# Edge sums of a graph network: the first eight groups scattered in pairs

## The chip, the cores and the metric

The kernel runs on one core of a Trainium2 chip. The metric is device time in microseconds of one execution, over a handful of runs. The core has five engines that run their own instruction streams and meet at semaphores: TensorE (PE, with its weight loads PEld), VectorE (DVE), ScalarE (ACT), GpSimd (POOL) and SyncE (SP), beside 16 DMA engines.

## The reference, cut to what matters

20000 nodes of 256 features, 5000 edges, sorted by destination. Four graph layers follow one another. The change lies in the first half of layer 0:

```python
h = relu(layernorm(x))
e = relu(edge_feat @ We1 + be1) @ We2 + be2       # 5000 x 256
msg = relu(h[src] + e)                            # 5000 x 256
out_h = segment_sum(msg, dst, num_segments=20000) # added per destination node
out = mlp((1 + eps) * h + out_h)                  # layer 0, then layers 1 to 3
```

## The kernel before, in words

`edge_sums` computes `out_h` into the DRAM array `agg0`. The edges are cut into 10 groups of GE = 500, each group into G = 4 tiles of TE = 125 edges, one edge to a partition. The loops are unrolled, so group t of the text is `t.g` in the code.

What happens to a group, by engine:

- GpSimd fetches the source rows `x[src]` with four indirect DMAs (`fetch`), up to 7 groups ahead (EARLY), into four buffers (RB = 4).
- TensorE computes the edge network: `into_hidden` (16 products), then `into_messages` (32 products of f32, 256 columns, into the PSUM banks `p_m[0]` and `p_m[1]`). VectorE adds the product to the normalised source row (`m_added`), ScalarE rectifies it.
- VectorE, in `targets`, compares the destinations of the group with each other. `same` says which edges share a destination, and is used twice. The counts in `in_block` and `in_group` say whether an edge has an earlier one of the same destination in its group; such an edge gets a put index beyond the array (`skip`), so only the first edge of a destination writes. And TensorE, in `add_up`, multiplies `same` with the messages, so that this first edge carries the sum of the group. ScalarE copies the sums into `rows`, again four buffers.
- GpSimd, in `add`, scatters the 500 rows with four indirect DMAs that add to `agg0`. An adding DMA reads its target and writes it back, and two groups may share a destination. So each group waits for the landing of the group before (`put`), the only order between scatters.

Beside this each group ranks its edges for later stages (`one_hots`, `rest`, `look_and_add`, `read`, `rank`): small products on TensorE between the large ones, and many short operations on VectorE.

The order on each engine is written out by hand. TensorE's body(t): `into_messages(t)`, `look_and_add(t+1, 0)`, `into_hidden(t+1)`, `add_up(t, 0)`, `look_and_add(t+1, 1)`, `add_up(t, 1)`. VectorE's body(t): `read` and `rank` of t, `one_hots(t+1, 0)`, `rest(t+1, 0)`, the additions `m_added` of t, then for t+1 `statistics`, `read`, `one_hots`, `rest`, `targets`, `rank`, `shift_rows`. `targets(t+1)` ends with a wait for the scatter of group t-3, which used the same put index buffer. GpSimd's queue holds seven fetches, the wait for the zeroing of `agg0` (five DMAs of 4 MB by SyncE, L597), and then `add(t)` and `fetch(t+7)` in turn. The stage ends with a barrier; `node_network` starts behind it.

Of the kernel before, what the change touches and what calls it, by code (L numbers as in the profile page):

```python
# [6 lines left out]
BF16 = mybir.dt.bfloat16  # L7
I32 = mybir.dt.int32
U16 = mybir.dt.uint16
ALU = mybir.AluOpType  # L10
# [10 lines left out]
G = 4  # L21
# [438 lines left out]
def edge_sums(nc, K, A, F, table, agg0):  # L460
# [15 lines left out]
    RB = 4  # L476
    EARLY = 7
    FIRST = 2 * GE
    with ExitStack() as ctx:
        def sb(name, shape, dt=F32):  # L480
            return ctx.enter_context(nc.sbuf_tensor(name, shape, dt))
# [43 lines left out]
        junk = sb("em_junk", [TE, S, G, BE], BF16)  # L525
        junk_g = sb("em_junk_g", [TE, BT, GE], BF16)
        in_group = sb("em_in_group", [TE, BT])
        skip = sb("em_skip", [TE, 2, G])
        put_idx = sb("em_put_idx", [TE, RB, G], I32)
        rows = sb("em_rows", [TE, RB, G, D])  # L530
# [44 lines left out]
        put_idx_ready = sem("put_idx_ready")  # L575
        s_mm = sem("s_mm")
        rows_ready = sem("rows_ready")
        passed = sem("passed")
        block = ctx.enter_context(nc.Block())
        steps = [Step(g // RB, g % RB, RB, NG) for g in range(NG)]  # L580

        @block.sync
        def _(sp):
# [22 lines left out]
        @block.gpsimd  # L606
        def _(pool):
            pool.memset(K["src_col"][:, NT:], 0)
            pool.memset(K["dst_col"][:, NT:], 0)
            pool.memset(before[:, :], 1.0).then_inc(masks_set, 1)  # L610
            pool.memset(above[:, :], 1.0).then_inc(masks_set, 1)
            pool.iota(iota_hi[:, :], [[1, NH]], base=0, channel_multiplier=0,
                      allow_small_or_imprecise_dtypes=True).then_inc(const_ready, 1)
            pool.iota(iota_lo[:, :], [[1, LO]], base=0, channel_multiplier=0,
                      allow_small_or_imprecise_dtypes=True).then_inc(const_ready, 1)
            pool.wait_ge(masks_set, 2)
            pool.affine_select(out=before[:, GE - TE:GE], in_=before[:, GE - TE:GE], compare_op=ALU.is_gt, fill=0.0,
                               base=0, pattern=[[-1, TE]], channel_multiplier=1).then_inc(const_ready, 1)
            pool.affine_select(out=above[:, :], in_=above[:, :], compare_op=ALU.is_gt, fill=0.0,
                               base=0, pattern=[[1, NH]], channel_multiplier=-1).then_inc(const_ready, 1)  # L620
            for b in range(RB):
                open_slot(pool, K, put[b], 16 * G)

            def fetch(t):
                b = t.slot(RB)
                pool.wait_ge(idx_ready, t.g + 1)
                if t.g >= RB:
                    pool.wait_ge(h_ready, t.g - RB + 1)
                pool.sem_inc(passed, 1)
                for j in range(G):  # L630
                    pool.indirect_dma_start(x[:, b, j, :], None, A["x"], IOA(idx[:, b, j:j + 1], 0),  # L631
                                            bounds_check=N - 1, oob_is_err=False).then_inc(x_in[b], 16)

            def add(t):
                b = t.slot(RB)
                pool.wait_ge(put_idx_ready, t.g + 1)
                pool.wait_ge(rows_ready, t.g * NB + NB + 1)
                if t.g >= 1:
                    last = t.ahead(-1)
                    pool.wait_ge(put[last.slot(RB)], (last.round(RB) + 1) * (16 * G))  # L640
                pool.sem_inc(passed, 1)
                for j in range(G):
                    pool.indirect_dma_start(agg0[:, :], IOA(put_idx[:, b, j:j + 1], 0), rows[:, b, j, :], None,  # L643
                                            bounds_check=N - 1, oob_is_err=False,
                                            compute_op=ALU.add).then_inc(put[b], 16)

            for t in steps[0:EARLY]:
                fetch(t)
            pool.wait_ge(zeroed, 16 * ZN)
            for t in steps:  # L650
                add(t)
                if t.ahead(EARLY).exists():
                    fetch(t.ahead(EARLY))
            for b in range(RB):
                pool.wait_ge(put[b], (1 + (NG - b + RB - 1) // RB) * (16 * G))

        @block.vector
        def _(dve):
            dve.memset(zeros, 0.0).then_inc(zeros_ready, 1)
            dve.memset(zero_b[:, :], 0.0).then_inc(zero_b_ready, 1)  # L660
            dve.memset(ones[:, :], 1.0)
            dve.wait_ge(key_in, 16 * S)
            for b in range(RB):
                dve.tensor_copy(idx[:, b, :], K["src_col"][:, b * G:(b + 1) * G]).then_inc(idx_ready, 1)
# [64 lines left out]
            def targets(t):  # L729

                b = t.slot(2)
                for j in range(G):
                    n = (j + 1) * TE
                    ins = dve.tensor_scalar(same[:, b, at_tile[j]:at_tile[j] + n],
                                            key_row[0][0:TE, bass.ds(t.g * GE, n)],
                                            K["dst_f"][:, bass.ds(t.g * G + j, 1)], None, ALU.is_equal)
                ins.then_inc(same_ready, 1)
                dve.wait_ge(same_ready, t.g + 1)
                for j in range(G):
                    n, end = (j % BT + 1) * TE, at_tile[j + 1]  # L740
                    ins = dve.scalar_tensor_tensor(out=junk[:, 0, j, 0:n], in0=same[:, b, end - n:end], scalar=1.0,
                                                   in1=earlier[:, BE - n:BE], op0=ALU.mult, op1=ALU.mult,
                                                   accum_out=in_block[:, j // BT, j % BT:j % BT + 1])
                for j in range(BT, G):
                    n = (j + 1) * TE
                    ins = dve.scalar_tensor_tensor(out=junk_g[:, j - BT, 0:n], in0=same[:, b, at_tile[j]:at_tile[j] + n],
                                                   scalar=1.0, in1=before[:, GE - n:GE], op0=ALU.mult, op1=ALU.mult,
                                                   accum_out=in_group[:, j - BT:j - BT + 1])
                ins.then_inc(counted, 1)
                dve.wait_ge(counted, t.g + 1)  # L750
                dve.tensor_scalar(skip[:, b, 0:BT], in_block[:, 0, 0:BT], 0.5, float(SKIP), ALU.is_gt, ALU.mult)
                dve.tensor_scalar(skip[:, b, BT:G], in_group[:, :], 0.5, float(SKIP), ALU.is_gt, ALU.mult) \
                   .then_inc(skip_ready, 1)
                dve.wait_ge(skip_ready, t.g + 1)
                dve.wait_ge(put[t.slot(RB)], t.round(RB) * (16 * G))
                dve.tensor_tensor(put_idx[:, t.slot(RB), :], skip[:, b, :], K["dst_f"][:, bass.ds(t.g * G, G)], ALU.add) \
                   .then_inc(put_idx_ready, 1)
# [8 lines left out]
            def shift_rows(t):  # L766
                b = t.slot(2)
                dve.wait_ge(s_mm, t.g * NB + 2)
                dve.wait_ge(h_ready, t.g + 1)
                dve.tensor_tensor(m[:, b, :, :], h[:, b, :, :], b2[:, :].unsqueeze(1).to_broadcast([TE, G, D]),  # L770
                                  ALU.add).then_inc(h_shifted, 1)

            def body(t):
                b = t.slot(2)
                read(t, 1)
                rank(t, 1)
                if t.ahead(1).exists():
# [122 lines left out]
        def _(pe):  # L900
# [35 lines left out]
            def into_messages(t, c):  # L936
                b = t.slot(2)
                pe.wait_ge(hid_ready, t.g * HC + 2 * HC)
                pe.wait_ge(m_added, t.g * NB + c + 1)
                for jj in range(BT):  # L940
                    j = BT * c + jj
                    for k in range(HC):
                        mm = pe.matmul(p_m[c][:, jj, :], hid[:, b, k, j * TE:(j + 1) * TE], w2[:, k, :],  # L943
                                       start=(k == 0), stop=(k == HC - 1))
                mm.then_inc(m_mm, 1)

            def add_up(t, c):
# [9 lines left out]
                                       start=(j == i), stop=(j == G - 1))  # L957
                mm.then_inc(s_mm, 1)

            def body(t):  # L960
                into_messages(t, 0)
                into_messages(t, 1)
# [4 lines left out]
                if t.ahead(1).exists():  # L967
                    look_and_add(t.ahead(1), 1)
                add_up(t, 1)

            pe.wait_ge(w1_in, 32)
            into_hidden(steps[0])
# [1465 lines left out]
def gnn(nc, A, out):  # L2438
# [9 lines left out]
    with ExitStack() as ctx:  # L2448
        def sb(name, shape, dt=F32):
# [3 lines left out]
            "signals": [], "token": sb("token", [1, 32, 4]), "token_n": -1,  # L2453
            "ident": sb("ident", [P, P]), "iota_p": sb("iota_p", [P, 1]), "eps": sb("eps_col", [P, 1]),
            "dst_col": sb("dst_col", [TE, NT + 2 * G], I32), "src_col": sb("src_col", [TE, NT + 2 * G], I32),
            "same": sb("same_dst", [P, E], BF16), "dst_f": sb("dst_f", [TE, NT]),
            "ord": sb("ord", [TE, NT, 2]),
        }
        constants(nc, K)
# [6 lines left out]
        with ExitStack() as ctx_r:  # L2466
            C = Sorted(nc, ctx_c, ctx_own, 2 * E)
            R = Records(nc, ctx_r, signals(nc, K, "rc"), K, A, table, rec_d, rec_c)
            node_network(nc, K, A, F, R, C, agg0, rec_c, out)
        ctx_f.close()  # L2470
        reuse_signals(nc, K)
        H3 = A["L3_gnn_attn_forward"].shape[1]
        V = {"edges": E, "rec": sb("rec_dst", [TE, NT, RD]), "at_src": sb("at_src", [TE, NT], I32),
# [53 lines left out]
```

## Time and profile before

| | us |
|---|---|
| median of 3 runs | 1659.19 (1658.99 to 1662.89) |
| profiled execution, own time | 1662.43 |
| its span | 1660.5 |
| busy in the whole span: TensorE, VectorE, ScalarE, GpSimd | 1276.0, 944.3, 559.9, 976.3 |
| granted TensorE clock, mean | 0.854 |
| edge stage, start of span to the first instructions behind its barrier | 286.5 |
| scatters: first issue, last issue | 132.7, 276.5 |

A row of a timeline gives the start in the span and the duration, then engine, line of the kernel, operation and tensors, and in brackets how long the engine had been idle and what released it. "issue" as a releaser means that the profile shows none; in GpSimd's rows a wait for a landing is shown so. Groups can be counted off in the rows: GpSimd's scatters come in fours, the message products in blocks of 32. Consecutive instructions of one engine overlap a little, so the distance of their starts is smaller than a duration.

### The profile page before, as it was taken

The numbers are of one execution on the slowest core, as the hardware profiler recorded it, in microseconds if no ns is written. First come the engines' busy times: TensorE is split into PE (matmuls) and PEld (weight loads), VectorE is DVE, ScalarE is ACT, GpSimd is POOL, SyncE is SP. The second block draws the span as 40 slices with busy tenths as digits, with TensorE's granted clock in tenths as the row PEclk, the third lists the DMA queues.
The fourth block names the chain that finished last, engine by engine and source line by source line (L and its number), as shares of the span: only waits on it lengthen the run. The fifth ranks groups of instructions, "written<-read, shape, count | busy, mean of one in ns | idle before, by whom it ended". The sixth has DMA issues, their size and how long they took to land. (4 is left out here: it accounts for less than half of the span.)

```text
span 1660.5 us, 17933 instructions
## 1 busy us (share of the span) xinstructions
PE 1276.0 (77%) x4950; PEld 866.9 (52%) x4950; DVE 944.3 (57%) x2573; ACT 559.9 (34%) x1109; POOL 976.3 (59%) x742
## 2 busy tenths in 40 slices
PE   5992993999979999999995677661688678636554
PEld 3761773666656666666664555551333333235553
DVE  6864884444453444444441687772486766724586
ACT  2431442333323333333331233320554454136310
POOL 7306754878218762778852876625885774256176
PEclk8995997899989999999997688886778788757665
DMA  8984433445534448656643444423334342222133
GB/s 262 265 229 109 72 45 59 130 130 154 152 102 134 139 141 155 191 175 189 195 148 89 105 124 111 112 78 96 91 93 109 85 111 79 70 67 68 41 110 89
DMA packets 153638, 203.53 MB, mean 123 GB/s; under 512 B 70598, under 2 KB 108175, under 8 KB 153574
## 3 DMA queue, kind: packets, MB, share of 16 engines
q1 hardware_dynamic: 70932, 136.44, 26.4%
q0 software_dynamic: 80128, 60.07, 17.5%
q10 hardware_dynamic: 2514, 6.30, 1.1%
q8 instruction: 24, 0.39, 0.1%
q14 instruction: 40, 0.33, 0.1%
HBM read 107.04 MB, written 98.25 MB: 124 GB/s over the span
## 5 line engine op out<-in xcount | busy, mean ns | idle before, releaser
L1246 PE MATMUL nn_p_o<-nn_w,nn_hid 128*128 128x256 f32 x1248 | 281.6, 384 | 10.9 <-ACT nn_hid L1179 10.9
L1228 PE MATMUL nn_p_h<-nn_h_t,nn_w 128*128 128x512 f32 (+1 forms) x640 | 279.1, 589 | 0.9 <-DVE nn_h_t L1140 0.9
L1246 PEld LDWEIGHTS nn_p_o<-nn_w,nn_hid 128*128 128x128 f32 x1248 | 235.3, 191 | 49.7 <-issue 18.0
L1228 PEld LDWEIGHTS nn_p_h<-nn_h_t,nn_w 128*128 128x128 f32 x640 | 121.5, 192 | 135.8 <-issue 133.8
L348 POOL DMA_INDIRECT rec_by_node<-rc_rec,rc_rank x80 | 99.4, 1242 | 92.3 <-DVE rc_rank L341 59.3
L643 POOL DMA_INDIRECT agg<-em_rows,em_put_idx x40 | 83.4, 2086 | 96.1 <-issue 89.6
L1155 DVE TENSOR_TENSOR nn_x<-nn_x,nn_p_o 128x512 f32<-128x512 f32 x80 | 54.9, 688 | 146.3 <-PE nn_p_o L1246 141.3
L1331 POOL DMA_INDIRECT rl_x<-agg,so_peer x80 | 104.4, 1305 | 56.3 <-issue 56.0
L155 ACT ACTIVATE nn_std<-nn_mean_var,eps_col 128x4 f32<-128x4 f32 x40 | 11.9, 297 | 359.5 <-DVE nn_mean_var L150 359.5
L1140 DVE COPY nn_h_t<-nn_p_t 128x512 f32<-128x512 f32 x40 | 27.7, 692 | 174.4 <-PE nn_p_t L1217 174.4
L277 POOL DMA_INDIRECT rc_got<-node_table,rc_idx x80 | 110.0, 1375 | 27.0 <-issue 26.0
L1648 POOL DMA_INDIRECT out_x<-al_spare,so_put x60 | 80.6, 1344 | 76.8 <-issue 45.2
L1113 POOL DMA_INDIRECT so_x_own<-agg,so_own x72 | 96.7, 1343 | 38.6 <-issue 38.6
L1467 PE MATMUL rl_p_o<-rl_w,rl_run 128*125 128x256 f32 x320 | 100.0, 481 | 24.0 <-DVE rl_run L1399 24.0
L1179 ACT ACTIVATE nn_hid<-nn_p_h,nn_b 128x512 f32<-128x512 f32 x160 | 103.8, 675 | 32.0 <-PE nn_p_h L1228 32.0
L1467 PEld LDWEIGHTS rl_p_o<-rl_w,rl_run 128*125 128x125 f32 x320 | 76.7, 246 | 44.2 <-DVE rl_run L1399 28.8
L2302 POOL DMA_INDIRECT out_x<-a_rows,a_idx x40 | 61.9, 1547 | 39.0 <-issue 32.7
L169 ACT ACTIVATE nn_h<-nn_x,nn_shift,nn_rstd 128x256 f32<-128x256 f32 x160 | 82.5, 588 | 0.9 <-DVE nn_shift L162 0.9
L2077 POOL DMA_INDIRECT ms_x<-x_by_record,ms_idx x40 | 51.0, 1275 | 48.5 <-DVE ms_idx L2086 39.1
L631 POOL DMA_INDIRECT em_x<-in_x,em_idx x40 | 57.6, 1441 | 35.2 <-ACT nn_h L169 21.7
L932 PE MATMUL em_p_h<-em_ef_t,em_w 128*128 128x500 f32 x160 | 72.0, 604 | 7.2 <-DMA em_b<-in_L_gnn_be_by_part 6.8
L943 PE MATMUL em_p_m<-em_w,em_hid 128*125 128x256 f32 x320 | 72.2, 384 | 0.0
(292 smaller groups left out, 2538.3 us busy)
## 6 DMA issues: line engine op xcount, KB each, us to landing
agg<-nn_x SPq DMA_DIRECT2D x5, 4000.0 KB, 52.5
nn_x<-in_x SPq DMA_DIRECT2D x39, 512.0 KB, 5.4
nn_agg<-agg SPq DMA_DIRECT2D x39, 512.0 KB, 6.9
agg<-nn_x SPq DMA_DIRECT2D x39, 512.0 KB
out_x<-nn_x SPq DMA_DIRECT2D x39, 512.0 KB
x_by_record<-so_x_own SPq DMA_DIRECT2D x20, 500.0 KB
al_spare<-x_by_record SPq DMA_DIRECT2D x20, 375.0 KB
em_ef_t<-in_edge_attr_t ACTq DMA_DIRECT2D x10, 500.0 KB, 10.7
```

The source lines that it names most:

```text
L169: ins = act.activation(h[:, j, :], x[:, j, :], ACT.Relu, bias=self.shift[:, b, j:j + 1], scale=self.rstd[:, b, j:j + 1])
L277: pool.indirect_dma_start(self.got[:, b, s, j, :], None, self.table[:, :], IOA(self.idx[:, b, s, j:j + 1], 0), bounds_check=self.N - 1, oo ...
L348: pool.indirect_dma_start(self.rec_c[:, :], IOA(self.rank[:, t, 1 + s:2 + s], 0), self.rec[:, t, col:col + RC], None, bounds_check=self.re ...
L643: pool.indirect_dma_start(agg0[:, :], IOA(put_idx[:, b, j:j + 1], 0), rows[:, b, j, :], None, bounds_check=N - 1, oob_is_err=False, comput ...
L943: mm = pe.matmul(p_m[c][:, jj, :], hid[:, b, k, j * TE:(j + 1) * TE], w2[:, k, :], start=(k == 0), stop=(k == HC - 1))
L1113: pool.indirect_dma_start(C.x_own[:, i, :], None, agg0[:, :], IOA(C.own[:, i:i + 1], 0), bounds_check=N - 1, oob_is_err=False).then_inc(C. ...
L1179: act.activation(hid[:, t.slot(2), k, :], p_h[k][:, :], ACT.Relu, bias=b1[:, k:k + 1]) \
L1228: mm = pe.matmul(p_h[k][:, 0:n], w1[:, c, k * P:(k + 1) * P], h_t[:, b, c, 0:n], start=(c == 0), stop=(c == DC - 1))
L1246: mm = pe.matmul(p_o[c][:, jj, :], hid[:, b, k, j * P:(j + 1) * P], w2[:, k, :], start=(k == 0), stop=(k == HC - 1))
L1331: pool.indirect_dma_start(x[:, b, j, :], None, x1_dram[:, :], IOA(C.peer[:, i:i + 1], 0), bounds_check=N - 1, oob_is_err=False).then_inc(x ...
L1467: mm = pe.matmul(p_o[c][:, jj, :], run[:, t.slot(2), k, j * TE:(j + 1) * TE], w[:, k, :], start=(k == 0), stop=(k == DC - 1))
L1648: pool.indirect_dma_start(out[:, :], IOA(C.put[:, i:i + 1], 0), spare[:, k, j - 1, :], None, bounds_check=N - 1, oob_is_err=False).then_in ...
```

## The change

The first eight groups are taken as four pairs (0,1), (2,3), (4,5), (6,7). The first of a pair "leads", the second "follows".

- In `targets` of a following group VectorE also compares its destinations with those of the leading group (`same_x`, four comparisons of 500 columns) and counts the matches (`in_pair`, four counts). An edge is now also skipped if its destination occurs in the leading group.
- After `add_up` of the following group TensorE multiplies `same_x` with the following group's messages (`add_across`, two halves of 16 products) into the banks `p_m`, and VectorE adds the result to the leading group's `rows` (`add_cross`, at the head of the next group's body). `into_messages` of the next group waits until its bank has been read.
- The two groups of a pair then have no destination in common among what they write. The leading group's scatter waits for `cross_added`, and for the landings of both groups before it; the following group's scatter waits for no landing.
- Groups 8 and 9 are as before, one after the other.
- The allocation of the tensor `same_dst`, which later stages use, moves behind the edge stage.

```diff
+    PAIRS = 4
...
+        same_x = sb("em_same_x", [TE, G, GE])
+        all_x = sb("em_all_x", [TE, GE], BF16)
+        junk_x = sb("em_junk_x", [TE, G, GE], BF16)
+        in_pair = sb("em_in_pair", [TE, G])
+        in_both = sb("em_in_both", [TE, G])
...
+        def leads(t):
+            return t.g < 2 * PAIRS and t.g % 2 == 0
+        def follows(t):
+            return t.g < 2 * PAIRS and t.g % 2 == 1
...
@@ GpSimd, add(t)
-                if t.g >= 1:
-                    last = t.ahead(-1)
-                    pool.wait_ge(put[last.slot(RB)], (last.round(RB) + 1) * (16 * G))
+                if leads(t):
+                    pool.wait_ge(cross_added, t.g + 2)
+                if t.g >= 1 and not follows(t):
+                    for k in (1, 2):
+                        last = t.ahead(-k)
+                        pool.wait_ge(put[last.slot(RB)], (last.round(RB) + 1) * (16 * G))
...
@@ VectorE, targets(t)
+                if follows(t):
+                    for j in range(G):
+                        dve.tensor_scalar(same_x[:, j, :], key_row[0][0:TE, bass.ds((t.g - 1) * GE, GE)],
+                                          K["dst_f"][:, bass.ds(t.g * G + j, 1)], None, ALU.is_equal)
...
+                if follows(t):
+                    for j in range(G):
+                        ins = dve.scalar_tensor_tensor(out=junk_x[:, j, :], in0=same_x[:, j, :], scalar=1.0,
+                                                       in1=all_x[:, :], op0=ALU.mult, op1=ALU.mult,
+                                                       accum_out=in_pair[:, j:j + 1])
...
+                if follows(t):
+                    dve.tensor_tensor(in_both[:, 0:BT], before_2, in_pair[:, 0:BT], ALU.add)
+                    dve.tensor_tensor(in_both[:, BT:G], before_4, in_pair[:, BT:G], ALU.add).then_inc(both_ready, 1)
+                    dve.wait_ge(both_ready, t.g // 2 + 1)
+                    before_2, before_4 = in_both[:, 0:BT], in_both[:, BT:G]
...
@@ VectorE, shift_rows(t)
+                if t.g >= 2 and follows(t.ahead(-2)):
+                    dve.wait_ge(cross_mm, t.g - 1)
...
+            def add_cross(t):
+                first = t.ahead(-1)
+                dve.wait_ge(rows_ready, first.g * NB + NB + 1)
+                for c in range(NB):
+                    at = rows[:, first.slot(RB), BT * c:BT * c + BT, :]
+                    dve.wait_ge(cross_mm, first.g + c + 1)
+                    dve.tensor_tensor(at, at, p_m[c][:, :, :], ALU.add).then_inc(cross_added, 1)
...
@@ VectorE, body(t), at its head
+                if t.g >= 1 and follows(t.ahead(-1)):
+                    add_cross(t.ahead(-1))
...
@@ TensorE, into_messages(t, c)
+                if t.g >= 1 and follows(t.ahead(-1)):
+                    pe.wait_ge(cross_added, t.g - 1 + c)
...
+            def add_across(t, c):
+                b = t.slot(2)
+                pe.wait_ge(m_added, t.g * NB + NB + 2)
+                for i in range(c * BT, (c + 1) * BT):
+                    for j in range(G):
+                        mm = pe.matmul(p_m[c][:, i - c * BT, :], same_x[:, j, i * TE:(i + 1) * TE], m[:, b, j, :],
+                                       start=(j == 0), stop=(j == G - 1))
+                mm.then_inc(cross_mm, 1)
...
@@ TensorE, body(t), at its end
+                if follows(t):
+                    add_across(t, 0)
+                    add_across(t, 1)
```

## Rows read from the trace of the kernel before

**Rows 1.** The page, busy tenths in 40 slices of 41.5 us: TensorE.
```profile
PE   5992993999979999999995677661688678636554
```

**Rows 2.** Stretches of the edge stage: busy us (instructions) of each engine, clock, DMA.
```profile
120.00:132.00 12.00, 1.85 (x9) 1.27 (x7) 0.00 (x0) 0.00 (x0) 0.00 (x0) 0.76 0.14 38
...
174.10:194.70 20.60, 20.60 (x94) 15.35 (x93) 17.30 (x77) 8.42 (x15) 15.22 (x9) 1.00 0.50 82
...
215.20:235.80 20.60, 20.60 (x94) 15.36 (x93) 17.99 (x80) 8.42 (x15) 12.83 (x7) 1.00 0.34 37
```

**Rows 3.** Timeline of GpSimd: first scatters of groups 0, 1, 4, 6, 9.
```profile
132.66 2.03 POOL L643 DMA_INDIRECT agg<-em_rows,em_put_idx  x1 [52.99 <-issue]
...
149.08 2.31 POOL L643 DMA_INDIRECT agg<-em_rows,em_put_idx  x1 [1.14 <-DVE em_put_idx L756]
...
196.72 1.98 POOL L643 DMA_INDIRECT agg<-em_rows,em_put_idx  x1 [4.96 <-issue]
...
226.16 1.99 POOL L643 DMA_INDIRECT agg<-em_rows,em_put_idx  x1 [5.57 <-issue]
...
269.34 2.24 POOL L643 DMA_INDIRECT agg<-em_rows,em_put_idx  x1 [4.92 <-issue]
...
276.45 2.00 POOL L643 DMA_INDIRECT agg<-em_rows,em_put_idx  x1 [0.30 <-issue]
286.47 1.30 POOL L238 MEMSET rc_rec<- 125x1440 f32 x1 [8.02 <-POOLq L85]
```

**Rows 4.** Line 643, the scatters: duration in ns (min/median/max), and issue to landing.
```profile
L643 POOL DMA_INDIRECT agg<-em_rows,em_put_idx x40: 1979/1991/2639, 132.7 to 276.5; - x40
...
DMA to landing us min/median/max: 5.5/6.0/10.4
```

**Rows 5.** Timeline of TensorE.
```profile
114.78 7.07 PE L943 MATMUL em_p_m<-em_w,em_hid 128*125 128x256 f32 x32
154.79 0.45 PE L916 MATMUL em_p_look<-em_run,em_hot_hi_t 80*125 80x256 bf16 x1 [32.95 <-DVE em_run_rest L708]
...
165.56 3.19 PE L956 MATMUL em_p_s<-em_m,em_same 125*125 125x256 f32 x14
...
178.10 0.27 PE L916 MATMUL em_p_look<-em_run,em_hot_hi_t 80*125 80x256 bf16 x1
...
186.12 3.19 PE L956 MATMUL em_p_s<-em_m,em_same 125*125 125x256 f32 x14
...
232.88 7.07 PE L943 MATMUL em_p_m<-em_w,em_hid 128*125 128x256 f32 x32
...
253.45 7.07 PE L943 MATMUL em_p_m<-em_w,em_hid 128*125 128x256 f32 x32
```

**Rows 6.** Timeline of ScalarE: the last copy of sums.
```profile
267.69 0.58 ACT L865 COPY em_rows<-em_p_s 125x512 f32<-125x512 f32 x1 [1.77 <-PE em_p_s L956]
```

**Rows 7.** Timeline of VectorE.
```profile
148.06 0.16 DVE L756 TENSOR_TENSOR em_put_idx<-em_skip,dst_f 125x4 int32<-125x4 f32 x1 [35.61 <-DMA agg<-em_rows,em_put_idx]
...
148.28 1.23 DVE L770 TENSOR_TENSOR em_m<-nn_h,em_b 125x1024 f32<-125x1024 f32 x1
...
178.90 1.40 DVE L145 BATCH_NORM_STATS2 em_stats<-em_x 125x6 f32<-125x256 f32 x4
...
195.57 0.68 DVE L708 TENSOR_TENSOR em_run_rest<-em_p_hist,em_run 80x512 bf16<-80x512 f32 x1
```

**Rows 8.** VectorE's groups by line and shape: busy us, mean ns of one, idle before.
```profile
L783 DVE TENSOR_TENSOR em_m<-em_m,em_p_m 125x512 f32<-125x512 f32 x20 | 13.5, 680 | 20.9 <-PE em_p_m L943 20.9
...
L746 DVE SCALAR_TENSOR_TENSOR em_junk_g<-em_same,em_before 125x500 bf16<-125x500 f32 x10 | 6.8, 676 | 0.0
...
L734 DVE TENSOR_SCALAR em_same<-em_dst_row,dst_f 125x500 f32<-125x500 uint16 x10 | 4.9, 489 | 0.0
```

**Rows 9.** Stretches behind the long idle time of TensorE, columns as in Rows 2.
```profile
157.38:158.50 1.12, 1.12 (x3) 0.62 (x3) 1.12 (x10) 0.78 (x2) 1.12 (x1) 0.50 0.40 43
...
160.50:162.00 1.50, 1.50 (x5) 0.76 (x4) 1.50 (x10) 0.68 (x1) 1.32 (x1) 1.00 0.52 81
```

More of the change, by code:

```diff
@@ L577, in edge_sums @@
         rows_ready = sem("rows_ready")
+        both_ready = sem("both_ready")
+        cross_mm = sem("cross_mm")
+        cross_added = sem("cross_added")
         passed = sem("passed")
@@ L661, in _ @@
             dve.memset(ones[:, :], 1.0)
+            dve.memset(all_x[:, :], 1.0)
             dve.wait_ge(key_in, 16 * S)
@@ L748, in targets @@
                                                    accum_out=in_group[:, j - BT:j - BT + 1])
+                if follows(t):
[3 more added lines that the diff above has]
+                                                       accum_out=in_pair[:, j:j + 1])
                 ins.then_inc(counted, 1)
                 dve.wait_ge(counted, t.g + 1)
-                dve.tensor_scalar(skip[:, b, 0:BT], in_block[:, 0, 0:BT], 0.5, float(SKIP), ALU.is_gt, ALU.mult)
-                dve.tensor_scalar(skip[:, b, BT:G], in_group[:, :], 0.5, float(SKIP), ALU.is_gt, ALU.mult) \
+                before_2, before_4 = in_block[:, 0, 0:BT], in_group[:, :]
+                if follows(t):
[3 more added lines that the diff above has]
+                    before_2, before_4 = in_both[:, 0:BT], in_both[:, BT:G]
+                dve.tensor_scalar(skip[:, b, 0:BT], before_2, 0.5, float(SKIP), ALU.is_gt, ALU.mult)
+                dve.tensor_scalar(skip[:, b, BT:G], before_4, 0.5, float(SKIP), ALU.is_gt, ALU.mult) \
                    .then_inc(skip_ready, 1)
@@ L2455, in gnn @@
             "dst_col": sb("dst_col", [TE, NT + 2 * G], I32), "src_col": sb("src_col", [TE, NT + 2 * G], I32),
-            "same": sb("same_dst", [P, E], BF16), "dst_f": sb("dst_f", [TE, NT]),
+            "dst_f": sb("dst_f", [TE, NT]),
             "ord": sb("ord", [TE, NT, 2]),
@@ L2470, in gnn @@
         ctx_f.close()
+        K["same"] = sb("same_dst", [P, E], BF16)
         reuse_signals(nc, K)
```

## The prediction

> **What bounds the kernel now.** The page's busy tenths come first: the edge stage fills the first seven slices of 41.5 us, and TensorE stands at 9 tenths in four of them but at 2 in the fourth and 3 in the seventh [rows 1]. The table of stretches says where: from 120 to 132 us TensorE works 1.85 of 12 us, while each period of 20.6 us after 174 has it busy for all of it at granted clock 1.00, and VectorE for 17.3 to 18.0 us [rows 2]. So the stage has two halves. In the first, agg0 is being zeroed and no scatter may start; in the second, two chains run side by side.
>
> The first chain is GpSimd's. The timeline shows group 0's scatter at 132.66, group 1's at 149.08, group 4's at 196.72, group 6's at 226.16 and group 9's at 269.34 [rows 3]: 72.6 us for the last five steps, 14.5 us each. One step is four issues 2.3 us apart, 9.2 us, and some 5.3 us in which GpSimd waits for the last landing (a landing takes 5.5 us or more from its issue) [rows 3, 4]. After the last issue at 276.45 the next stage opens at 286.47 [rows 3].
>
> The second chain is the arithmetic. VectorE stands for 35.61 us until group 0's scatter has landed, since put_idx of group 4 needs slot 0 again, and goes on at 148.06 [rows 7]; TensorE follows at 154.79 [rows 5]. From there TensorE has no gap: its blocks of message products (groups 8 and 9) start at 232.88 and 253.45, 20.57 us apart [rows 5], and ScalarE copies out the last rows of group 9 at 267.69, done at 268.27 [rows 6]. Group 9's scatter starts 1.1 us after that [rows 3]. The two chains end together, and this is the point of the forecast: shortening the scatter chain alone can bring 1.1 us and no more, and whatever lengthens the arithmetic of groups 4 to 9 comes through.
>
> **First half.** A pair adds to its second group: on VectorE four comparisons of 500 columns (489 ns each), four counts of 500 columns (676 ns), two small adds and a wait, and two additions of 512 columns out of PSUM (680 ns) [rows 8]. Taken by the pitch of such instructions in the timeline (starts lie some 0.08 us closer than durations) that is 1.7 + 2.5 + 0.4 = 4.6 us, and 1.2 us for the additions. On TensorE it adds 2 x 16 = 32 products of f32 with 256 columns, the number and form of a group's message products, so one more stretch of 7.0 us [rows 5]. Two pairs add at most 2 x (4.6 + 1.2) us to VectorE and 14 us to TensorE. VectorE stands idle from 112.45 to 148.06 [rows 7], so all of this is covered: cost 0. Without that cover it would be 14 us.
>
> What isn't covered is an order. The second pair's additions stand at the head of body(4), behind put_idx of group 4 and its landing at 148.06. The message products of group 4 now wait for them, because the cross products lie in their PSUM banks. Before, those ran at 114.78 inside the idle time [rows 5]. Now: shift_rows of group 4 ends at 149.4, the first addition at 150.1, and TensorE starts 7.0 us of products at the low clock. In the trace it took from 154.79 to 160.5 until the clock was full (0.50 at 157.38 to 158.50, 1.00 from 160.50) [rows 5, 9]. By that, 5.7 us at half speed do 2.85 us of the work and the remaining 4.2 us end at 160.0. The next look-up and hidden layer then take 8.0 us (178.10 to 186.12) to 168.0, where before they ended at 165.56 [rows 5]. Cost 2.5 us; bounds 0 (the clock is up) and 7 (nothing overlaps).
>
> **Second half, to the end of the cross products of groups 6 and 7.** Pairs (4,5) and (6,7) lie where TensorE has no gap: 2 x 7.0 = 14.0 us, bounds 13.8 and 14.1. VectorE's added 4.6 us in an odd group meets its slack. From the statistics at 178.90 to the end of the rest of the next group at 196.2 it needs 17.3 us [rows 7], with the addition, 21.9. The message products before that point must first reach it (0.2 us and the 0.6 us addition), so the look-up that TensorE wants 20.6 us after them comes after 22.7: TensorE waits 2.1 to 2.3 us in each odd group, two times 2.2 = 4.4 us. Bounds 0 (overlap absorbs it) and 9 (all 4.6 us twice). The two additions at the head of body(6) are hidden: 0.8 + 5.0 us until the next rest is done, under the 7.0 us of message products. The wait of into_messages on the first addition costs nothing, since the second half of the cross products, 3.5 us, runs meanwhile. The new wait in shift_rows is met before it is reached.
>
> So the last cross product ends where the message products of group 8 started, 232.88, plus 2.5 + 14.0 + 4.4 = 253.8, and the second addition at 254.6. Only then may group 6's scatter start, since the leader waits for cross_added 8. It was at 226.16: 28.5 us later. Behind that wait on GpSimd's queue are all scatters of 6 to 9; the fetches are done long before.
>
> **The tail, where the gain sits.** From group 6's start to group 9's there were three full steps, 43.2 us [rows 3]. Now 6 to 7 has no landing in it: 9.2 + 2 x 14.5 = 38.2, some 5.2 us less (bounds 4.9 and 5.6, by the idle times in these rows; if eight in flight land later, the gain falls towards 0). Group 9 starts at 254.6 + 0.1 + 38.1 = 292.8, against 269.34: **23.4 us later**. The three other landings removed buy nothing: the pair (0,1) starts its second group at 148.2 instead of 149.08, (2,3) and (4,5) end before their successors' arithmetic is ready. By arithmetic, group 9's rows would be there at 253.8 + 20.6 + 14.8 = 289.2, 3.5 us ahead of the scatter chain; landings are what is late next. What follows the stage stands behind a barrier and moves as a whole.
>
> The Trainium skill, DMA: Bandwidth & Descriptors (Anatomy of one DMA), puts the fixed cost of a GpSimd-issued DMA at some 2.0 us, most of it the receipt of the write. The row shows 5.5 us at least [rows 4]. By the page the landings would be worth less and the arithmetic's 289.2 would decide, 19.9 us later; the row's value is taken.
>
> The skill's SBUF — State Buffer (Who interferes with whom) says that a VectorE instruction with two inputs in SBUF competes with a GpSimd instruction that reads SBUF; the four new counts are of that kind. The issues here take 1.98 us mostly and 2.64 at the worst [rows 4]. By the rule the sixteen issues of the tail could each stretch; that is the dear rival below, priced from the rows.
>
> **Sum.** The profiled execution took 1662.43 us with a span of 1660.5; the median of the runs is 1659.19, 3.2 below it. The difference of 23.4 us is put on the median: 1682.6 us.
>
> **Rivals.**
> 1. Only TensorE's added work counts (chance 0.17). VectorE's stalls and the moved message products vanish in overlaps: cross_added 8 comes at 247.7, group 9 by landings at 285.9, 16.6 later, and the gap closes further if landings shorten: 1673 to 1676 us. For it: VectorE's pieces overlap in the rows. Against: its slack of 2.6 us in 20.6 is less than 4.6.
> 2. Contention makes it dearer (0.12). VectorE's new counts and GpSimd's issues hold each other up: 16 issues at 2.64 instead of 1.98 are 10.6 us more, 34 us in all, 1693 us. For it: issues of up to 2.64 us while VectorE is busy. Against: the median is 1.99, with VectorE at 84 to 87% [rows 2, 4].
> 3. The other side (0.03): the landings bound the arithmetic as well, through the ring of four row buffers, so that each one removed lets TensorE run earlier. Then four landings of 5.2 us, 21 us, go against 14 us of products, and the time is 1652 us. It decides if TensorE waits for buffers in the second half. Against: it doesn't wait at all there at clock 1.00 [rows 2]; before 148 only the landing of group 0 counts, and that stays.
> 4. No difference (0.03): the products find idle time that the rows hide, 1659 us. Against: the same rows.
>
> The forecast has 0.65. About 0.3%, 5 us, is what a measurement of this kernel can tell from no change. Faster by more: 0.03, within: 0.03, slower by more: 0.94. The range of 8 in 10 is 1672 to 1692 us: down to rival 1, up to short of rival 2.
>
> **What would show it.** The new products as one block of 32 of some 7 us behind the group's sums, four times; message products of group 4 after 150 us, not at 115; a wait of about 2 us ahead of the look-up in groups 6 and 8; eight scatters 2.3 us apart three or four times; group 6's scatter near 255, group 9's near 293; the next stage near 310 instead of 286.5, and nothing changed behind it. Wrong if group 6's scatter starts before 245, or if the products are seen beside other work of TensorE at no cost, or if the stages behind the barrier change length.

## The result, and the profile after

| | before | changed | ratio, 95% interval |
|---|---|---|---|
| first timing | 1659.09 | 1686.88 (4 runs, 1681.37 to 1693.84) | 1.0173, 1.0123 to 1.0222 |
| second timing | 1659.74 | 1688.73 (6 runs, 1684.24 to 1697.67) | 1.0191, 1.0151 to 1.0231 |

The change costs 28 to 29 us. The profiled execution has a span of 1683.1 us against 1660.5.

**GpSimd.** Timeline of the changed kernel: the first scatters of groups 0, 4, 6, 7, 8 and 9, and the first instruction behind the barrier.

```profile
123.48 2.03 POOL L661 DMA_INDIRECT agg<-em_rows,em_put_idx  x1 [42.67 <-ACT em_rows L912]
...
199.52 1.98 POOL L661 DMA_INDIRECT agg<-em_rows,em_put_idx  x1 [17.80 <-issue]
...
252.01 1.98 POOL L661 DMA_INDIRECT agg<-em_rows,em_put_idx  x1 [33.74 <-issue]
...
261.15 2.46 POOL L661 DMA_INDIRECT agg<-em_rows,em_put_idx  x1 [0.30 <-issue]
...
276.36 1.98 POOL L661 DMA_INDIRECT agg<-em_rows,em_put_idx  x1 [5.77 <-issue]
...
290.11 1.98 POOL L661 DMA_INDIRECT agg<-em_rows,em_put_idx  x1 [4.91 <-issue]
...
307.08 1.30 POOL L238 MEMSET rc_rec<- 125x1440 f32 x1 [8.12 <-POOLq L85]
```

The reader should compare with [rows 3]. Group 7 starts 9.14 us after group 6 with 0.30 us of idle time: the landing between them is gone, as intended. But the leaders of the late pairs now stand for 17.80 and 33.74 us. Their last wait is not for a landing but for the arithmetic (`cross_added`): the cross products that group 6's scatter needs are the block at 243.15 in the next timeline.

The first line also shows something that makes the two traces hard to compare by absolute times: the first scatter starts at 123.48 instead of 132.66, because the zeroing of `agg0` ended earlier (its five DMAs took 48.9 us to land in the median instead of 52.5). So the times below are counted from VectorE's release (the end of its wait at put_idx of group 4) or from the first scatter.

**VectorE and TensorE.** Timeline of the changed kernel: VectorE's release, then TensorE from there to the last message products.

```profile
138.81 0.16 DVE L790 TENSOR_TENSOR em_put_idx<-em_skip,dst_f 125x4 int32<-125x4 f32 x1 [15.78 <-DMA agg<-em_rows,em_put_idx]
...
141.06 9.52 PE L992 MATMUL em_p_m<-em_w,em_hid 128*125 128x256 f32 x32 [8.82 <-DVE em_rows L816]
...
158.44 3.19 PE L1005 MATMUL em_p_s<-em_m,em_same 125*125 125x256 f32 x14
...
164.07 7.07 PE L992 MATMUL em_p_m<-em_w,em_hid 128*125 128x256 f32 x32
174.07 0.44 PE L963 MATMUL em_p_look<-em_run,em_hot_hi_t 80*125 80x256 bf16 x1 [2.92 <-issue]
...
176.65 8.54 PE L979 MATMUL em_p_h<-em_ef_t,em_w 128*128 128x500 f32 x16
185.03 3.19 PE L1005 MATMUL em_p_s<-em_m,em_same 125*125 125x256 f32 x14
...
190.67 7.07 PE L1015 MATMUL em_p_m<-em_m,em_same_x 125*125 125x256 f32 x32
197.57 7.07 PE L992 MATMUL em_p_m<-em_w,em_hid 128*125 128x256 f32 x32
...
218.14 7.07 PE L992 MATMUL em_p_m<-em_w,em_hid 128*125 128x256 f32 x32
227.83 0.44 PE L963 MATMUL em_p_look<-em_run,em_hot_hi_t 80*125 80x256 bf16 x1 [2.62 <-issue]
...
243.15 7.07 PE L1015 MATMUL em_p_m<-em_m,em_same_x 125*125 125x256 f32 x32
250.06 7.07 PE L992 MATMUL em_p_m<-em_w,em_hid 128*125 128x256 f32 x32
...
270.63 7.07 PE L992 MATMUL em_p_m<-em_w,em_hid 128*125 128x256 f32 x32
```

Three things are to be seen here that [rows 5] lack. In the late pairs the cross products (L1015) are blocks of 32 that take 6.9 us each, with nothing of TensorE beside them. The message products of group 4 start at 141.06, behind VectorE's additions to `em_rows`. And ahead of the look-ups in groups 6 and 8 TensorE stands for 2.92 and 2.62 us. Both times the look-up matmul behind the wait takes 0.44 us, where it takes 0.27 in [rows 5]. The stretches show why (busy us of each engine, clock, DMA share, GB/s):

```profile
174.07:176.65 2.58, 2.58 (x12) 2.47 (x13) 2.44 (x7) 1.23 (x2) 2.27 (x2) 0.50 0.24 23
...
180.00:185.03 5.03, 5.03 (x13) 2.29 (x12) 4.96 (x25) 2.03 (x3) 1.72 (x1) 1.00 0.46 49
...
227.83:230.41 2.58, 2.58 (x12) 2.47 (x13) 2.44 (x7) 1.23 (x2) 0.00 (x0) 0.50 0.02 6
```

The granted clock was at 0.50, the 1.2 GHz level, behind each of the two waits, and at 1.00 again by 180 us in the first case.

**The sum in the traces.** From the release to the next stage it was 286.47 - 148.06 = 138.4 us before and 307.08 - 138.81 = 168.3 after, 29.9 us more. From that next stage to the end of the span it was 1374.0 before and 1376.0 after.

### The profile page after: what moved, and what is told of

Same layout as the page of the kernel before. It is cut to its first block and busy times, and to the rows that moved or that the text cites. A ratio compares the mean times of both kernels' runs of the same rounds, so it can differ in the third digit from the quotient of the medians.

```text
span 1683.1 us, 18257 instructions
## 1 busy us (share of the span) xinstructions
PE 1301.3 (77%) x5078; PEld 889.0 (53%) x5078; DVE 968.1 (58%) x2638; ACT 559.7 (33%) x1109; POOL 977.0 (58%) x742
## 6 DMA issues: line engine op xcount, KB each, us to landing
agg<-nn_x SPq DMA_DIRECT2D x5, 4000.0 KB, 48.9
```

## The experiments

### How many pairs, one after another

The edit is one number, `PAIRS = 0, 1, 2, 3` instead of 4. This separates the pairs under the zeroing, (0,1) and (2,3), from those in the stretch in which TensorE has no gap.

> PAIRS = 0: no pair, all else of the change in place, the later allocation of same_dst and the memset of all_x with it. Theory (the arithmetic of groups 4 to 9 sets the end): as before, group 9's scatter 121 us after VectorE is released for group 4, ratio 1.00. Rival (the allocation or the spread of the zeroing makes the difference): the zeroing ends near 123 us as in the changed kernel, and part of the 28 us stays without any pair.

> PAIRS = 1: only groups 0 and 1 paired, all of it while agg0 is being zeroed. Theory: hidden, 0 to 2 us faster than with no pair, since the scatter chain starts its third group about 1 us earlier and the arithmetic allows 1.1 us. Rival (each pair costs the same 7 us, a quarter of the change): 7 us slower.

> PAIRS = 2: groups 0 to 3 paired. Theory: the products are hidden, but the message products of group 4 wait for the additions behind put_idx of group 4: the sums of group 4 start 2.1 us later after the release (19.6 instead of 17.5), the end moves by 2 us. Rival (each pair the same): 14 us slower.

> PAIRS = 3: groups 0 to 5 paired, one pair in the stretch where TensorE has no gap. Theory: 2 us of the moved products, 6.9 us of cross products and 6 us of the wait in group 5, of which 3 are the wait for VectorE and 3 the fall of the clock behind it: 15 us slower, group 9's scatter bound by its rows and no longer by a landing. Rival (stall without its clock, as predicted: 2.2 us): 11 us. Rival (each pair the same): 21 us.

| pairs | median, us | ratio to before, 95% | release to next stage, us | first scatter at |
|---|---|---|---|---|
| before | 1658.01 | | 138.4 | 132.66 |
| 0 | 1661.69 | 1.0010 (0.9985 to 1.0035) | 138.5 | 130.47 |
| 1 | 1664.33 | 1.0025 (1.0004 to 1.0045) | 139.0 | 125.64 |
| 2 | 1664.85 | 1.0035 (1.0010 to 1.0060) | 140.5 | 122.90 |
| 3 | 1672.83 | 1.0089 (1.0061 to 1.0117) | 149.5 | 124.42 |
| 4 (first timing) | 1686.88 | 1.0173 (1.0123 to 1.0222) | 168.3 | 123.48 |

The first pair costs 0.5 us in the stage, the second 1.5, the third 9.0 and the fourth 18.8. Equal costs are ruled out; the allocation of `same_dst` is too, as far as the stage goes. The first pair was expected to gain up to 2 us and gained nothing.

The totals agree with the stage only roughly. By the ratios one and two pairs are 4 and 6 us slower than before (intervals from 1 and 2 us up), where the stage is 0.6 and 2.1 us longer; the rest lies outside this stretch and stays open.

With three pairs the stage is 11.1 us longer in the trace, less than the theory's 15. Its trace says why. Timeline and one stretch of TensorE with three pairs:

```profile
173.16 0.29 PE L963 MATMUL em_p_look<-em_run,em_hot_hi_t 80*125 80x256 bf16 x1 [2.46 <-issue]
...
174.50 6.87 PE L979 MATMUL em_p_h<-em_ef_t,em_w 128*128 128x500 f32 x16
...
175.50:181.00 5.50, 5.50 (x14) 2.50 (x14) 5.36 (x28) 2.28 (x4) 4.58 (x4) 1.00 0.41 44
```

The wait in group 5 is there with 2.46 us, but the clock stayed at 1.00 and the hidden layer took 6.87 us as before. So this execution is the rival "stall without its clock", 11 us. The median of ten, 14.8 us above before (interval 10 to 19), is nearer the theory's 15, so the clock may have fallen in other executions of this kernel; only one was traced.

The fourth pair brings 18.8 us. By the start of the last message products, 116.4 us after the release with three pairs and 131.8 with four, 15.4 of them are TensorE's: 6.9 of products, 4.4 of wait and clock in group 7, and most of the rest in group 5, where the wait was longer this time and the clock fell. The other 3.3 us are the landings behind the late leader, which set the end again, where with three pairs group 8's scatter waited for its rows (11.56 us idle) and group 9's followed behind it.

### The comparison and the count in one pass

```diff
-    dve.tensor_scalar(same_x[:, j, :], key_row..., K["dst_f"]..., None, ALU.is_equal)
+    dve.scalar_tensor_tensor(out=same_x[:, j, :], in0=key_row..., scalar=K["dst_f"]..., in1=all_x[:, :],
+                             op0=ALU.is_equal, op1=ALU.mult, accum_out=in_pair[:, j:j + 1])
...
-    the four counts of same_x further down
```

> The changed kernel, but the comparison with the leading group and its count are one instruction each (four of 0.6 us instead of four of 0.4 and four of 0.6): VectorE's addition to an odd group falls from 4.6 to 2.9 us. Theory (VectorE's addition makes TensorE wait 2.9 and 2.6 us in groups 5 and 7, and the clock falls behind these waits, which costs 2.9 and 1.7 more): the waits shrink to about 1.1 us, the clock stays at 1.00, and from the release of VectorE to the next stage it takes 168.3 - 8 = 160 us. Rival (the 10.5 us beside the products come from something else, GpSimd's issues or the order of the waits): no change beyond 1 us.

> The changed kernel once more, timed beside the next one. The zeroing ended between 122.9 and 133.3 us in the traces so far, and the whole stage starts from there. Theory: from the first scatter to the next stage 183.6 us as in its first trace, two waits of 2.5 to 3 us ahead of the look-ups of groups 6 and 8, each followed by a stretch at clock 0.50; total 1.015 to 1.020 of before. Rival (the waits or the fall of the clock were a chance of one execution): 179 us or less.

> The one-pass comparison again, beside the changed kernel on the same chip and in more rounds, since the first timing had the noise of the zeroing in it. Theory: 6.7 us less from the first scatter to the next stage (176.9 against 183.6), and 4 to 8 us less in total. Rival (what is saved in the stage is given back later): total the same as the changed kernel's within 2 us.

Timeline of TensorE with the one-pass comparison (second run), at the place of the two waits:

```profile
173.95 0.29 PE L958 MATMUL em_p_look<-em_run,em_hot_hi_t 80*125 80x256 bf16 x1 [0.73 <-issue]
...
175.29 6.87 PE L974 MATMUL em_p_h<-em_ef_t,em_w 128*128 128x500 f32 x16
...
222.74 0.29 PE L958 MATMUL em_p_look<-em_run,em_hot_hi_t 80*125 80x256 bf16 x1 [0.56 <-issue]
```

The waits are 0.73 and 0.56 us and the clock stays up. From the release to the next stage it took 161.5 us in the first run and 159.0 in the second, against 168.3 and 168.2 for the changed kernel. So in the stage VectorE's added time goes through TensorE's waits and its clock: shown by both traces.

In the total the evidence is weaker. The first timing (1687.20, 1.0205 of before, 1.0147 to 1.0263) shows no gain over the changed kernel; there the first scatter of the profiled execution was at 133.31, 8 to 10 us later than in the changed kernel's traces. In the second, beside the changed kernel on one chip, the medians are 1680.73 and 1688.73, 8.0 us apart (1.0142, 1.0108 to 1.0175, against 1.0191, 1.0151 to 1.0231), and all six times of the one lie below all six of the other.

The repeated changed kernel shows the same two waits, with the clock falling somewhat later the first time:

```profile
175.92 0.29 PE L963 MATMUL em_p_look<-em_run,em_hot_hi_t 80*125 80x256 bf16 x1 [3.28 <-issue]
...
177.37 8.45 PE L979 MATMUL em_p_h<-em_ef_t,em_w 128*128 128x500 f32 x16
...
228.69 0.44 PE L963 MATMUL em_p_look<-em_run,em_hot_hi_t 80*125 80x256 bf16 x1 [2.86 <-issue]
...
231.28 8.80 PE L979 MATMUL em_p_h<-em_ef_t,em_w 128*128 128x500 f32 x16
```

### A quarter of the cross products

```diff
-                    for j in range(G):
-                        mm = pe.matmul(..., start=(j == 0), stop=(j == G - 1))
+                    for j in range(1):
+                        mm = pe.matmul(..., start=True, stop=True)
```

> The changed kernel with 8 cross products to a pair instead of 32 (only the first tile's messages of the following group are added across; the others are left out), every wait and all of VectorE's work kept. Theory (the products lie bare on TensorE): 1.7 us instead of 6.9 in each of the two late pairs, 10.4 us less, and the waits for VectorE as they were: 173 us from the first scatter to the next stage. VectorE must then follow sooner with the rest behind the additions, so up to 2 us a pair may come back as a new wait. Rival (the landings and VectorE set the end, the products are beside): within 2 us of 183.6.

```profile
172.13 0.29 PE L963 MATMUL em_p_look<-em_run,em_hot_hi_t 80*125 80x256 bf16 x1 [2.27 <-issue]
...
173.46 6.87 PE L979 MATMUL em_p_h<-em_ef_t,em_w 128*128 128x500 f32 x16
...
185.81 1.89 PE L1015 MATMUL em_p_m<-em_m,em_same_x 125*125 125x256 f32 x8
```

This timeline of TensorE shows eight products in 1.9 us and a wait of 2.27 us (2.12 in group 7). From the first scatter to the next stage it took 167.2 us against 183.6, 16.4 less where 10.4 was expected. The products are 9.9 us of it: the next block starts 1.96 us after them instead of 6.90, twice. The clock stayed at 1.00 behind both waits, which is worth the 4.6 us that it cost in the changed kernel (below); 1.9 us are left, of which 1.15 us are that the two waits together are shorter. The total, from a single execution, was 1666.88. The late products lie bare on TensorE: shown.

What this run leaves out is zero for these inputs. The edges come sorted by destination, so neighbouring groups share at most the destination at their common border, and its edges in the following group lie in that group's first tile unless there are more than 125 of them; with 5000 destinations drawn at random out of 20000 nodes there are not. So three quarters of the cross products, and most of what is left of them, add nothing but zeros: a pair bought with full comparisons and products pays for generality that sorted edges don't need.

### Six buffers for put_idx and rows

If the arithmetic is the chain that the pairs lengthen, they should pay once it is out of the way. In the kernel before it waits for group 0's landing since group 4 needs slot 0 of put_idx. With six buffers it doesn't.

```diff
-        put_idx = sb("em_put_idx", [TE, RB, G], I32)
-        rows = sb("em_rows", [TE, RB, G, D])
+        put_idx = sb("em_put_idx", [TE, PB, G], I32)
+        rows = sb("em_rows", [TE, PB, G, D])
...
-                dve.wait_ge(put[t.slot(RB)], t.round(RB) * (16 * G))
+                dve.wait_ge(put[t.g % PB], (t.g // PB + 1) * (16 * G))
... (PB = 6; the same in sums, add and add_cross; LEAD0 = 4 where the pairs start at group 4)
```

> The kernel before with six buffers instead of four for put_idx and rows, no pair. Theory (two chains, each sets the end): the arithmetic runs on past the release of group 0 and ends some 30 us earlier, but the chain of landings stays: group 9's scatter 136.7 us after group 0's as before, ratio 0.998 to 1.00. Rival (the chain of arithmetic was what mattered and the landings follow it): 10 us or more faster.

> Six buffers, the one-pass comparison, and only groups (4,5) and (6,7) paired. Theory: with the arithmetic ahead, each pair saves one landing of 5.2 us of the scatter chain: group 9's scatter 126 us after group 0's instead of 136.7, 10 us faster than before, ratio 0.994. Rival (eight scatters in flight land so much later that nothing is won, or contention of VectorE and GpSimd): ratio 1.00.

> Six buffers, one-pass comparison, groups 0 to 7 paired as in the change. Theory: four blocks of 7 us and some 1 us of wait each now all lie on the chain of arithmetic, and the landings of the first two pairs are worth little because fetches fill them: group 6's scatter waits for the arithmetic (near 100 us after group 0's), ratio 0.997 to 1.003. Rival (landings set the end wherever buffers are enough): 15 us faster.

> Six buffers, one-pass comparison, groups (4,5) and (6,7) paired, and one fetch more ahead of the first scatter (EARLY = 8). Theory: a fetch of 6.4 us between two scatter groups costs the chain 1.9 us beyond the landing that it lies beside, and the first step of the run without this was 18.0 us; so 144 us from the first scatter to the next stage instead of 146.2 and 153.8 before, and 8 to 10 us faster than before, ratio 0.994. Rival (the fetch waits for source rows and holds up the first scatter): no gain over six buffers with late pairs.

| six buffers and | median, us | ratio to before, 95% | first scatter to group 9's | to next stage |
|---|---|---|---|---|
| (before, four buffers) | 1659 | | 136.7 | 153.8 |
| no pair | 1664.50 | 1.0026 (0.9991 to 1.0060) | 135.7 | 152.8 |
| pairs (4,5), (6,7), one pass | 1652.79 | 0.9977 (0.9946 to 1.0009) | 129.1 | 146.2 |
| the four pairs, one pass | 1666.19 | 1.0054 (1.0027 to 1.0081) | 142.7 | 159.9 |
| pairs (4,5), (6,7), one pass, EARLY = 8 | 1652.54 | 0.9961 (0.9932 to 0.9990) | 124.4 | 141.4 |

ScalarE and GpSimd with six buffers and no pair, the last copy of sums and the scatter of group 9:

```profile
232.27 0.58 ACT L866 COPY em_rows<-em_p_s 125x512 f32<-125x512 f32 x1 [1.77 <-PE em_p_s L957]
...
267.98 1.98 POOL L644 DMA_INDIRECT agg<-em_rows,em_put_idx  x1 [5.03 <-issue]
```

The rows of group 9 are ready at 232.85, 35 us ahead of their scatter, and the stage is shorter than before by 1.0 us only. So the arithmetic alone gives next to nothing: the other chain ends at the same time. With the two late pairs on top, the landings removed are worth something for the first time: 6.6 us in the stage, and medians of 1652.79 against 1664.50 in one timing. With one fetch moved ahead of the first scatter, the timeline of GpSimd reads:

```profile
191.53 1.98 POOL L662 DMA_INDIRECT agg<-em_rows,em_put_idx  x1 [5.38 <-issue]
...
200.80 2.10 POOL L662 DMA_INDIRECT agg<-em_rows,em_put_idx  x1 [0.31 <-issue]
...
215.45 1.98 POOL L662 DMA_INDIRECT agg<-em_rows,em_put_idx  x1 [5.70 <-issue]
...
224.59 1.98 POOL L662 DMA_INDIRECT agg<-em_rows,em_put_idx  x1 [0.30 <-issue]
...
254.51 1.98 POOL L662 DMA_INDIRECT agg<-em_rows,em_put_idx  x1 [5.73 <-issue]
```

Both leaders wait some 5.5 us, a landing, and no longer for the arithmetic. This version is faster than both kernels, by 0.1 to 0.7% against before. No run has the earlier fetch and six buffers without a pair, so what each part brings in it is not separated in the total. The late pairs were expected at a ratio of 0.994 and came to 0.9977 without the earlier fetch, with no change still inside the interval; the first step of the chain took 18.0 us in that trace. All four pairs miss the expectation on the slow side: group 6's scatter waited 22.67 us for its arithmetic and started 105.1 us after the first, not 100. With four pairs the arithmetic is again the longer chain, even with six buffers.

## Why the prediction came out as it did

The direction and the main mechanism hold; one term was too small, because the fall of the clock behind TensorE's waits was left out of it. Step by step:

- **What bounds the kernel.** Two chains that end together. Shown: arithmetic that ends 35 us earlier leaves the stage the same to 1 us (six buffers), and arithmetic that ends later comes through (two, three and four pairs). That a shorter scatter chain alone brings nothing is argued from the 1.1 us in [rows 3, 6]; no run shortens it alone. One pair gained nothing, but hardly shortened the chain: the third group's scatter came 32.62 us after the first, with no pair 32.65.
- **First half, cost 0 but for the moved message products, 2.5 us.** Two pairs cost 2.1 us from the release to the next stage. The sums of group 4 started 158.44 - 138.81 = 19.6 us after the release instead of 17.5 [rows 5, 7]: 2.1 us, against 2.5.
- **Cross products of the late pairs, 14.0 us.** 13.8 us, and confirmed by the run with a quarter of them.
- **VectorE's addition makes TensorE wait in odd groups, 4.4 us.** This is the step that failed in its size. The message products of groups 5 and 7 to the look-up took 10.00 and 9.69 us instead of 6.91, 3.1 and 2.8 us more where 2.1 to 2.3 each were forecast. The rest is the clock: from that look-up to the sums it took 10.96 and 9.69 us instead of 8.02 [rows 5], 2.9 and 1.7 us more. In all 10.5 us, not 4.4; in the second trace of the same kernel it is 11.4. [Rows 9] showed what a cold start costs, and the working used it for group 4, but not for the two waits that it had itself found. Its upper bound for the term, 9 us, was below what happened.
- **The tail, 38.1 us from group 6's scatter to group 9's.** 290.11 - 252.01 = 38.1, 5.1 less than the 43.2 before. (The working has 38.2 and 38.1, and calls the difference to 43.2 some 5.2; it is 5.0 to 5.1.) Eight scatters in flight land no later: 5.77 us of idle time behind them.
- **Sum.** Group 9's scatter came 151.3 us after the release; 144.7 was forecast, and before it was 121.3. The stage became 29.9 us longer where 23.4 were forecast, and nearly all of the 6.5 us is the term above. The medians say 27.8 and 29.0 us more; the forecast of 1682.6 was 23.4 more. In absolute times the rows look closer than that (group 9's scatter at 290.11, forecast 292.8), but this is luck: the zeroing ended some 9 us earlier in this trace, which hides the 6.5 us.
- **Eight scatters in a row, three or four times.** Seen twice, in the late pairs. In the early ones four fetches lie between the two groups.
- **Rivals.** "Only TensorE's added work counts" needs the stalls to vanish by overlap; with VectorE's full addition they don't (2.62 to 3.28 us in two traces), and with the one-pass comparison 0.56 to 1.02 us of each is left. "Contention" put its price on GpSimd's issues: their median is 1.98 us and the longest 2.62, as in [rows 4], so it isn't there; on VectorE's side there may be some, see below. "Landings bound the arithmetic as well" holds for one landing only, group 0's, as six buffers show, and the change doesn't touch that one.

The Trainium skill, DMA: Bandwidth & Descriptors (Anatomy of one DMA), puts the fixed cost of a GpSimd-issued DMA at some 2.0 us. The row behind eight scatters says 5.77 us of waiting, and the removed landing made the tail 5.1 us shorter, so the measurement decides against that figure for these scatters.

The Trainium skill, SBUF — State Buffer (Who interferes with whom), says that when VectorE runs in one of its two-port modes, which a tensor_scalar can enter, whichever of VectorE and GpSimd issues first holds the shared ports and the other waits. Here it was VectorE that waited, if anything. The four comparisons of 500 columns, timeline of VectorE in the changed kernel, first with GpSimd idle, then beside its scatters:

```profile
96.94 1.64 DVE L753 TENSOR_SCALAR em_same_x<-em_dst_row,dst_f 125x500 f32<-125x500 uint16 x4
...
158.32 2.14 DVE L753 TENSOR_SCALAR em_same_x<-em_dst_row,dst_f 125x500 f32<-125x500 uint16 x4
```

The same in the kernel with three pairs, in group 5, beside scatters too:

```profile
157.83 1.69 DVE L753 TENSOR_SCALAR em_same_x<-em_dst_row,dst_f 125x500 f32<-125x500 uint16 x4
```

The half microsecond covers most of the difference between the forecast wait of 2.2 us and the 2.9 us seen, and the waits roughly follow it: where the four comparisons took 1.69 us, TensorE waited 2.46 us (three pairs, group 5) and 2.12 us (a quarter of the products, group 7), where they took 2.11 to 2.46 us, it waited 2.62 to 3.28. But scatters ran beside all of these, so that alone doesn't stretch them. No run here removed GpSimd's issues; contention as the cause is argued, not shown.

## What to carry to other kernels

When two chains end together, work added to shorten one is paid in full by the other: ask of an edit first on which chain its own cost lies. Of the four removed landings only the last shortened the end of the stage, by 5.1 us, and the arithmetic that removed them ended 26 us later on the other chain, with group 6's scatter waiting for it. The same idea paid once deeper buffers had taken the arithmetic out of the way, the comparison was cheaper, and the pairs were put only where the scatter chain had nothing else to do. And a wait of TensorE is priced with the clock behind it: here 5.9 us of waits brought another 4.6 us of half speed.

## What the hardware showed that was not expected

- **The clock fell behind short waits.** These are the waits ahead of the look-ups of groups 6 and 8. Behind waits of 2.62, 2.86 and 2.92 us the granted clock was 0.50 at once; behind 3.28 us it was 0.94 for the look-up and then 0.56. Behind 2.12, 2.27 and 2.46 us it stayed at 1.00, as behind the shorter ones, 0.19 to 1.16 us, of the kernels with the one-pass comparison. Where it fell, TensorE's work behind the wait took 1.7 to 3.2 us longer, so that a half microsecond of VectorE's time more could cost several times as much.
- **The end of the zeroing wanders.** Five transfers of 4 MB set the first scatter, and over fourteen traces it came between 122.75 and 133.31 us, with no order by the number of pairs (133.31 was one with four pairs, 122.75 too). Everything behind moves with it. It is likely a part of why single executions of one kernel here differ by up to 23 us, and why the one-pass edit, clear in the stage, needed a second timing. What makes it wander stays open.
- **Stage and total don't agree to the last microsecond.** The fastest version is 12.4 us shorter in its stage by the traces (141.4 against 153.8) and 2 to 11 us in the timing. The stages behind took between 1372.4 and 1383.5 us in the traces; with one trace each for most kernels this isn't settled.
